# Self-attention projects keys ahead of queries, and weight splits change places around it

## The edit

The key weights are loaded, split and multiplied first, the query weights second. The key banks are emptied by ScalarE and VectorE between the products, and VectorE makes the low parts of the value weights after that. VectorE makes the low parts of the cross-attention key weights (`xqkv`, 1) between `logits(0)` and `logits(1)`, `v_out(1)` comes ahead of `logits(1)`, and F1 is evacuated between `logits(2)` and `logits(3)`. ScalarE evacuates F1 ahead of the split of (`xqkv`, 2). The last fill `V 0 5` gets a point F11 of its own, and the second half of the split of `wp` goes ahead of its evacuation on both engines.

```diff
 
-PIECES = [("qkv", 0, KD), ("qkv", 1, KD), ("qkv", 2, KD), ("ctx0", 0, KD // 2), ("ctx0", 1, KD // 2), ("xqkv", 1, KD),
+PIECES = [("qkv", 1, KD), ("qkv", 0, KD), ("qkv", 2, KD), ("ctx0", 0, KD // 2), ("ctx0", 1, KD // 2), ("xqkv", 1, KD),
           ("xqkv", 2, KD), ("wo", 0, KD), ("xqkv", 0, KD), ("ctx1", 0, KD // 2), ("expert", 0, KD), ("ctx1", 1, KD // 2),
...
         ("F5", [("V", 0, 1)]), ("F6", [("V", 0, 2)]), ("F7", [("V", 0, 3)]), ("F8", [("V", 0, 4), ("K", 2, 0)]),
-        ("F9", [("K", 2, 1)]), ("F10", [("K", 3, 0), ("K", 3, 1), ("V", 0, 5)])):
+        ("F9", [("K", 2, 1)]), ("F10", [("K", 3, 0), ("K", 3, 1)]),
+        ("F11", [("V", 0, 5)])):
     FILL_AT[_point] = [(unit, 0, 1) for unit in _units]
...
             first, halves = raw_of(0), (slice(0, KD // 2), slice(KD // 2, KD))
-            sp.dma_start(first[:, halves[0], :], qkv_w[0][:, halves[0], :]).then_inc(first_ld, 16)
+            sp.dma_start(first[:, halves[0], :], qkv_w[1][:, halves[0], :]).then_inc(first_ld, 16)
             sp.dma_start(ident[:], ident_in).then_inc(ident_ld, 16)
-            sp.dma_start(first[:, halves[1], :], qkv_w[0][:, halves[1], :]).then_inc(raw_ld[0], 16)
+            sp.dma_start(first[:, halves[1], :], qkv_w[1][:, halves[1], :]).then_inc(raw_ld[0], 16)
             sp.dma_start(decay_row[:], decay).then_inc(decay_ld, 16)
...
             for kd in range(KD // 2):
-                split(chunks_of(PIECE["qkv", 0])[kd])
+                split(chunks_of(PIECE["qkv", 1])[kd])
             for b in range(LB):
...
             for kd in range(KD // 2, KD):
-                split(chunks_of(PIECE["qkv", 0])[kd])
+                split(chunks_of(PIECE["qkv", 1])[kd])
 
...
             act.activation(softplus[:, 2, :], softplus[:, 1, :], ACT.Ln).then_inc(sp_act, 1)
-            split_piece("qkv", 1)
-
-            def qk_out(i):
-                act.wait_ge(qk_mm, i + 1)
-                src = psum[:, 4 + i % 4, 0:NTK]
-                if i < KD:
-                    act.activation(qT[:, i, :], src, ACT.Identity, bias=qkb_col[:, i:i + 1],
-                                   scale=1.0 / WS).then_inc(qk_ev, 1)
-                    return
+            split_piece("qkv", 0)
+
+            def queries_out(f):
+                act.wait_ge(qk_mm, KD + f + 1)
+                act.activation(qT[:, f, :], psum[:, 4 + f, 0:NTK], ACT.Identity, bias=qkb_col[:, f:f + 1],
+                               scale=1.0 / WS).then_inc(qk_ev, 1)
+
+            def keys_out(f):
+
+                act.wait_ge(qk_mm, f + 1)
                 for j in range(HB // 2):
                     r = slice(HD * j, HD * j + HD)
-                    last = act.activation(kbd[r, i - KD, :, j, :], src[r, :].rearrange("p (b t) -> p b t", b=LB),
-                                          ACT.Identity, bias=qkb_col[r, i:i + 1], scale=1.0 / WS)
+                    last = act.activation(kbd[r, f, :, j, :], psum[r, 4 + f, 0:NTK].rearrange("p (b t) -> p b t", b=LB),
+                                          ACT.Identity, bias=qkb_col[r, KD + f:KD + f + 1], scale=1.0 / WS)
                 last.then_inc(k_ev, 1)
...
             act.wait_ge(qkb_ld, 16)
-            qk_out(0)
-            qk_out(1)
-            qk_out(2)
+            act.wait_ge(kbd_set, 1)
+            for f in range(KD):
+                keys_out(f)
+            queries_out(0)
             split_piece("qkv", 2)
-            qk_out(3)
-            act.wait_ge(kbd_set, 1)
-            qk_out(4)
-            qk_out(5)
-            qk_out(6)
-            qk_out(7)
+            for f in range(1, KD):
+                queries_out(f)
             split_piece("ctx0", 0)
...
             exponentials(1)
+            evacuate("F1")
             split_piece("xqkv", 2)
-            evacuate("F1")
             turned_probs(0)
...
             split_half("wp", 0, 1)
+            evacuate("F11")
             act.wait_ge(ident_ld, 16)
...
             for kd in range(KD // 2):
-                split(chunks_of(PIECE["qkv", 0])[kd])
+                split(chunks_of(PIECE["qkv", 1])[kd])
             for b in range(LB):
...
             for kd in range(KD // 2, KD):
-                split(chunks_of(PIECE["qkv", 0])[kd])
+                split(chunks_of(PIECE["qkv", 1])[kd])
             dve.wait_ge(sp_act, 1)
...
                                      op0=ALU.max, op1=ALU.add).then_inc(sp_dve, 1)
-            split_piece("qkv", 1)
-            split_piece("qkv", 2)
+            split_piece("qkv", 0)
             dve.wait_ge(qkb_ld, 16)
...
 
-            def keys_out(i):
-
-                dve.wait_ge(qk_mm, i + 1)
+            def keys_out(f):
+
+                dve.wait_ge(qk_mm, f + 1)
                 for j in range(HB // 2, HB):
                     r = slice(HD * j, HD * j + HD)
-                    last = dve.tensor_scalar(kbd[r, i - KD, :, j, :],
-                                             psum[r, 4 + i % 4, 0:NTK].rearrange("p (b t) -> p b t", b=LB), 1.0 / WS,
-                                             qkb_col[r, i:i + 1], ALU.mult, ALU.add)
+                    last = dve.tensor_scalar(kbd[r, f, :, j, :], psum[r, 4 + f, 0:NTK].rearrange("p (b t) -> p b t", b=LB),
+                                             1.0 / WS, qkb_col[r, KD + f:KD + f + 1], ALU.mult, ALU.add)
                 last.then_inc(k_ev2, 1)
...
 
-            keys_out(4)
-            keys_out(5)
-            keys_out(6)
-            keys_out(7)
+            for f in range(KD):
+                keys_out(f)
+                dve.wait_ge(k_ev, f + 1)
+            split_piece("qkv", 2)
             dve.wait_ge(rows_ld, 16)
...
             logits(0)
+            split_piece("xqkv", 1)
+            v_out(1)
             logits(1)
-            v_out(1)
-            split_piece("xqkv", 1)
             invert_sums(0)
             logits(2)
+            evacuate("F1")
             logits(3)
             invert_sums(1)
-            evacuate("F1")
             split_piece("xqkv", 2)
...
             split_half("wp", 0, 1)
+            evacuate("F11")
 
...
 
-                need(pe, qk_ev, min(i - 3, KD))
-                w, f = i // KD, slice(i % KD * P, i % KD * P + P)
+                need(pe, k_ev, i - 3)
+                need(pe, k_ev2, i - 3)
+                w, f = 1 - i // KD, slice(i % KD * P, i % KD * P + P)
                 product(psum[:, 4 + i % 4, 0:NTK], lambda kd: (wqkv_hi[:, w, kd, f], wqkv_lo[:, w, kd, f]),
...
             fill("F10")
+            fill("F11")
 
```

## What the kernel has to compute

```python
x = x + self_attn(layernorm(x))              # (16, 100, 512), 16 heads of 32
#   q, k, v = x @ qkv_w.T + qkv_b
#   logits = q.k / sqrt(32) - softplus(decay)[h] * |i - j|;  softmax;  @ v;  @ out_w.T + out_b
x = x + cross_attn(layernorm(x), ctx)        # ctx (16, 722, 512)
#   q = x @ Wq;  k, v = ctx @ Wk, ctx @ Wv;  softmax(q.k * SCALE) @ v;  @ W_proj + b_proj
x = x + moe(layernorm(x))                    # router, top 6 of 16, sum_e gate_e * (x @ expert_w[e])
```

## Where the time went without the edit

| what | before |
|---|---|
| time, median of 3 (lowest) | 246.34 us (246.29) |
| the profiled execution | 245.45 us, span 243.7 us on its slowest core |
| busy: PE, DVE, ACT, POOL | 91%, 71%, 63%, 56% of the span |
| 30 to 35 us: ACT busy, PE busy | 5.00, 4.41 of 5 us |
| 40 to 55 us: ACT busy, PE busy | 14.93, 14.98 of 15 us |
| 85 to 90 us: PE busy | 3.52 of 5 us |
| one `scale_probs` pass on POOL | 1.52 us |

### Its profile

One profiled execution on the slowest core, in us unless ns is written; L12 is line 12 of the kernel. 1 busy time (PEld: TensorE's weight loads), 2 busy tenths in 40 slices (PEclk: granted clock), 3 DMA queues, 4 the chain that ended last, 5 costly groups with the idle time before them and its releaser, 6 DMA issues.

```text
span 243.7 us, 6556 instructions; the slowest of 8 cores (239.9 to 243.7 us)
## 1 busy us (share of the span) xinstructions
PE 220.8 (91%) x2625; PEld 169.5 (70%) x2625; DVE 174.2 (71%) x315; ACT 153.3 (63%) x375; POOL 136.0 (56%) x135
## 2 busy tenths in 40 slices
PE   7399898999999979998999877978699799999994
PEld 3297446555586656765666556968689799999993
DVE  1758898487656754679796885799533989899543
ACT  2759799997464345887998979569333396333000
POOL 5089934705054014666788755558689835503992
PEclk9979999999999999999999999799999999999999
DMA  6999893418906980849479920001589144650001
GB/s 185 282 280 305 309 297 113 172 26 282 170 15 111 132 207 3 127 173 231 73 193 176 352 85 3 3 3 8 96 273 382 77 143 143 239 175 4 0 3 67
DMA packets 11802, 36.03 MB, mean 148 GB/s; under 512 B 4018, under 2 KB 7858, under 8 KB 8826
## 3 DMA queue, kind: packets, MB, share of 16 engines
q1 hardware_dynamic: 11772, 35.62, 52.6%
HBM read 30.14 MB, written 0.42 MB: 125 GB/s over the span
## 4 chain that ended last, share of the span: by engine, by line
PE 60%; DVE 13%; ACT 9%; DMA 9%; POOL 3%; issue 3%; SPq 1%; ACTq 0%; DVEq 0%
PE psum L1274 48%; DMA raw<-xqkv_w 5%; DMA raw<-qkv_w 4%; DVE negm L1124 4%; PE psum L1475 3%; POOL P_lo L612 3%; PE psum L1533 2%; ACT probs L739 2%; ACT wx_hi L659 2%; PE psum L1501 2%; DVE ew_lo L893 2%; ACT P_hi L848 1%; ACT P L850 1%; DVE wqkv_lo L893 1%; PE psum L1484 1%
## 5 line engine op out<-in xcount | busy, mean ns | idle before, releaser
L612 POOL TENSOR_TENSOR P_lo<-P,P_hi 128x400 f16<-128x400 f32 (+1 forms) x48 | 52.0, 1092 | 39.1 <-ACT P L850 38.9
L1274 PE MATMUL psum<-nT_hi,ew_hi 128*128 128x100 f16 (+1 forms) x384 | 67.5, 223 | 0.2 <-ACT plain L764 0.2
L1274 PE MATMUL psum<-nT_hi,ew_lo 128*128 128x100 f16 (+1 forms) x384 | 67.7, 223 | 0.0
L1274 PE MATMUL psum<-nT_lo,ew_hi 128*128 128x100 f16 (+1 forms) x384 | 67.6, 223 | 0.0
L893 DVE SCALAR_TENSOR_TENSOR ew_lo<-raw,ew_hi 128x512 f16<-128x512 f32 x64 | 49.0, 809 | 0.8 <-ACT ew_hi L659 0.7
L659 ACT ACTIVATE ew_hi<-raw 128x512 f16<-128x512 f32 x64 | 37.1, 633 | 11.2 <-DMA raw<-expert_w 10.4
L1274 PEld LDWEIGHTS psum<-nT_hi,ew_hi 128*128 128x128 f16 x384 | 37.9, 99 | 0.5 <-ACT plain L764 0.4
L1274 PEld LDWEIGHTS psum<-nT_lo,ew_hi 128*128 128x128 f16 x384 | 37.9, 99 | 0.1
L1274 PEld LDWEIGHTS psum<-nT_hi,ew_lo 128*128 128x128 f16 x384 | 37.9, 99 | 0.0
L626 POOL TENSOR_TENSOR acc<-acc,tmp 128x400 f32<-128x400 f32 (+1 forms) x15 | 24.3, 1623 | 20.5 <-DVE tmp L1016 18.8
L1124 DVE TENSOR_REDUCE negm<-psum 100x1 f16<-100x722 f32 x32 | 28.9, 907 | 8.9 <-PE psum L1475 8.6
(11 more groups left out here) (165 smaller groups left out, 506.6 us busy)
## 6 DMA issues: line engine op xcount, KB each, us to landing
raw<-expert_w SPq DMA_DIRECT2D x16, 1024.0 KB, 7.3
raw<-xqkv_w SPq DMA_DIRECT2D x3, 1024.0 KB, 9.1
raw<-ctx SPq DMA_DIRECT2D x4, 722.0 KB, 9.5
KS<-k_hi SPq DMA_DIRECT2D x16, 180.5 KB, 4.7
raw<-qkv_w SPq DMA_DIRECT2D x2, 1024.0 KB, 11.8
KS<-k_lo SPq DMA_DIRECT2D x8, 180.5 KB, 5.8
raw<-qkv_w SPq DMA_DIRECT2D x2, 512.0 KB, 6.7
raw<-out_w SPq DMA_DIRECT2D x1, 1024.0 KB, 6.2
```

Of the source, the lines that this page charges most:

```text
L612: pool.tensor_tensor(P_lo[r][0:m, 0:HB * T], P32[n % len(P32)][0:m, :], P_hi[r][0:m, 0:HB * T], ALU.subtract).then_inc(p_los, 1)
L1274: mm = pe.matmul(dst, a, b, start=(n == 0), stop=(n == 3 * KD - 1), skip_group_check=parts > 1)
```

## Timing with the edit

The kernel now needs 1.1% more time.

| | before | changed |
|---|---|---|
| time, median (lowest) | 246.31 us (245.98) | 249.11 us (248.78) |
| ratio, 95% interval | | 1.0114 (1.0074 to 1.0154) |
| the profiled execution | 245.45 us, span 243.7 us (core 3) | 248.91 us, span 247.1 us (core 6) |
| spans of the 8 cores | 239.9 to 243.7 us | 242.5 to 247.1 us |

The change made the kernel slower by about 2.8 us.

What follows compares the result with a forecast made beforehand. The prediction took TensorE as full from the second turning until the maxima. It summed 246.3 + 0.7 (middle) - 1.2 (end), with nothing from the start, to 245.9 us, range 244.2 to 247.3.

Steps and rivals of the forecast that it cites:

- the middle's +0.7: Between the start and the maxima: second turning at 42.0 us and not 41.34, TensorE then full, booked as +0.7 us.
- a stall of ScalarE for the second logits: Middle, ScalarE: second quarter's logits end near 34.1 us but are wanted at 33.3, a stall of 0.8 us.
- The gain booked inside that step: Middle, TensorE: evacuating the first key fills before the split lets the next fill start near 38.0 us, not 39.49.
- the 2.2 us of split: Middle, ScalarE: evacuating the first key fills before the split gives back 2.2 us.
- The second turning: Middle, TensorE: sums inverted near 40.4 us, scaled on GpSimd until 42.0, turned at 42.0 and not 41.34.
- Nothing from the start: Start: first scores about 0.8 us earlier, worth nothing later because the next weights still land at 28.31 us.
- The end: Before the first maximum: VectorE's last two low parts (1.28 us) move into its wait, about -1.2 us.
- The slower one: Whole kernel: TensorE's idle stretches and later buffer release cost 1.5 us more in the middle, end gains half: 247.2 us.
- The faster one: Whole kernel: the 2.2 us given back in the middle survive, 244.0 us.

## Afterwards

### Why the prediction was wrong

The prediction said 245.9 us: nothing from the start, +0.7 us in the middle, -1.2 us at the end (which add up to 245.8). The kernel takes 249.1 us, 2.8 us more than before.

In what follows a quarter is one batch row and eight heads of self-attention, a low part the second float16 half of a weight, and a fill a key or value product of cross-attention that TensorE runs between the quarters. Turning transposes a quarter's probabilities on TensorE. The key weights are those of cross-attention.

The main cause is the new order in the middle, where VectorE makes the low parts of the key weights ahead of the second quarter's logits, and both engines evacuate the first key fills earlier. This part alone makes the kernel before 1.7% slower (250.41 us, ratio 1.0170, 1.0118 to 1.0222); with it undone and the rest of the change kept the kernel takes 246.16 and 245.89 us in the two executions that count, beside 246.12 before.

- The step that failed is the middle's +0.7. It had the right mechanism, a stall of ScalarE for the second logits and a late second turning, and the wrong sizes. The stall was said to be 0.8 us, from four low-part passes at 2.48 us. They took 4.31 us on the slowest core, and 3.2 to 4.7 on all, since they now overlap GpSimd's context low parts; the stall was 2.44 us. On all eight cores the stall is the length of the passes less 1.86 to 1.88 us, so passes of 2.48 us would have given 0.6 (an estimate from these rows). One pass took up to 2.93 us against about 0.68. With the passes back behind GpSimd's work they took 2.48 to 2.70 us, and the stall was gone. The Trainium skill, "SBUF — State Buffer", section "Who interferes with whom", says that a VectorE instruction with two inputs in SBUF contends with a GpSimd instruction that reads SBUF, and one of the two fully waits. The trace agrees: these passes read `raw` and the high part, both in SBUF.
- The gain booked inside that step, TensorE's second fill at 38.0 us and not at 39.49, did not come. From ScalarE's start on the key weights it took 11.5 us to that fill, before it was 11.2: the stall and the wait for the fills ate the 2.2 us of split that had been moved behind.
- The second turning was put at 0.7 us late. Counted from the key weights it is 2.9 us late (15.9 against 13.0), with TensorE idle 1.33 and 2.38 us around it. On all eight cores this turning comes 13.5 us plus ScalarE's stall after that start, so by estimate 1.8 us of the 2.9 are the longer passes (4.31 - 2.48) and the other 1.1 us would be there without them, where 0.7 was booked. The fourth logits waited behind the evacuation, so the sums were inverted at 43.75 us; the low parts that follow met GpSimd's scaling and took 4.85 us against 3.40 before.
- The clock stood nowhere in the prediction. It named TensorE's new idle stretches only in the sentence on how it could end slower, and put them at nothing in the sum. On the slowest core TensorE was busy 2.28 of 6 us, and there and on two more its granted clock then fell from 1.00 to 0.50 (2.4 to 1.2 GHz); the next step took 7.7 to 7.8 us, and 6.1 on the five cores that kept the clock. The three are the slowest of that execution, and the metric is the slowest. With 12 idle products in the wait no core fell and the step was 6.1 us, but the kernel was still at 1.0081 (1.0037 to 1.0125). So the clock is a part of the loss, about 0.8 us by the ratios and not resolved from zero, and not its main part.
- "Nothing from the start" is not refuted in time, keys first alone giving 1.0029 (0.9987 to 1.0070), but neither of its reasons held. The scores were to start 0.8 us earlier; on average over the cores they began at 26.0 us with keys first alone and 25.5 in the changed kernel, before at 24.7 (on core 6, the changed kernel's slowest, at 26.57 and 24.06 before; there TensorE waited 1.74 us for the first key bank, behind a second piece of weights that ScalarE had waited 2.36 us for). The key weights were to land when they did: ScalarE began on them, on average over the cores, at 28.6 to 29.9 us in the seven traces of kernels with keys first, and at 27.8 to 28.6 us in the three without. What delays them is open.
- The end was right: the wait for the fourth maximum went from 1.48 to 0.27 us, and this part alone gives 0.9956 (0.9921 to 0.9991), 1.1 us.
- The two other cases of the prediction do not add up as told. The slower one, 247.2 us, is 246.3 + 1.5 - 0.6, so its 1.5 us stand in the place of the 0.7 and not on top of it. The faster one, 244.0, would be 242.9 if 2.2 us survived beside the end's 1.2.

On core 6, which can be compared with itself, the sums meet. The key weights came 2.4 us later (30.02 against 27.64), from there to the third turning it took 4.5 us longer (23.6 against 19.2), of which 1.6 lie behind the clock's fall, and the rest was 2.2 us shorter (193.5 against 195.7; with the new end alone this rest is 1.8 us shorter on average over the cores); 2.4 + 4.5 - 2.2 is the 4.6 us by which its span grew, to rounding. The middle's two steps do not add up one by one. With only the low parts put back the kernel is still at 1.0066 (1.0037 to 1.0095), with only the evacuation put back at 250.32 us in one execution: each alone leaves ScalarE and TensorE a long wait in the same ten microseconds.

### What to carry to other kernels

Before low parts or any VectorE work on two operands in SBUF are moved, look at what GpSimd does in the new place: four passes went from 2.5 to as much as 4.7 us. An evacuation moved ahead of independent work must find its product finished, otherwise the engine that was never idle (ScalarE, 17.9 of 18 us) starts to wait; with that one line moved on ScalarE, and VectorE's order left as before, the kernel was at 1.0083 (1.0053 to 1.0113). And a new idle stretch of TensorE is priced with the clock that follows it, on the slowest core.

### What the runs showed that was not expected

A low-part pass of 0.68 us took up to 2.93 us beside GpSimd passes of 1.53 us each (6.11 us for four), while GpSimd itself lost little there (6.11 to 6.56 us for four). Which of the two waits is not fixed. On core 3 of the kernel with idle products VectorE's passes kept their 2.48 us and GpSimd's four took 8.64:

```profile
32.54 2.48 DVE L893 SCALAR_TENSOR_TENSOR wx_lo<-raw,wx_hi 128x512 f16<-128x512 f32 x4
...
27.82 8.64 POOL L577 TENSOR_TENSOR ctx_lo<-raw,ctx_hi 128x722 f16<-128x722 f32 x4 [4.81 <-ACT ctx_hi L660]
```

ScalarE stood 1.92 us for the second maxima there too, since these passes began 2.0 us after its start on the key weights and not 0.7. What decides who waits was not tried.

Of eight cores with nearly the same idle stretch some fell to half the clock and others not: with TensorE busy 6.28 of 10 us from 36 to 46 us core 6 fell, and with 6.46 core 2 (4.00, 0.66, 1.80 and 0.00 in the four windows) did not.
